# Rebuilding the gating stage of a triangle-gate and mixture-of-experts kernel: statistics in batches, roots on ScalarE, five choices

## What was changed

The statistics of B are taken in two batches of a half (24 and 40 columns) ahead of and within the first gates; the inverse root is a Sqrt on ScalarE, then a reciprocal and one refining step on VectorE, in place of a power on GpSimd. The gate writes x1 straight into `rows`, and ScalarE's copy goes. The choice goes over five batches (32 and 32 columns, then 32, 16 and 16) in place of three (64, then 28 and 36), and the rows of a batch are scattered behind it; the first choice of each half stands within its gates, the second of half 0 behind its end. The logit matmul gets 128 columns, 8 of them the router's. At the start eight weight loads are awaited first, behind the first statistics of x, and the other eight later. The FFN weights are loaded expert by expert within half 1, and the bias of the first FFN matmul is added on VectorE from a broadcast copy, in place of a one-row matmul.

```diff
-SPLIT = 28
-BATCHES = ((0, 0, NC), (1, 0, SPLIT), (1, SPLIT, NC))
-AHEAD = 7
+BATCHES = ((0, 0, 32), (0, 32, NC), (1, 0, 32), (1, 32, 48), (1, 48, NC))
+FIRST = 24
...
+                    elif 3 <= n < 3 + NE:
+                        e = n - 3
+                        sp.dma_start(W1s[:, e, :], W1v[:, e, :]).then_inc(fw_loaded, 16)
+                        sp.dma_start(W2s[:, e, :, :], W2v[:, e, :, :]).then_inc(fw_loaded, 16)
+
+            sp.dma_start(b1b, b1.rearrange("(o e) d -> o (e d)", o=1).broadcast_to([P, NE * H])).then_inc(fw_loaded, 16)
...
+            def scatter(b):
+                _, j0, j1 = BATCHES[b]
+                pool.wait_ge(s.tail_done, b + 1)
+                for j in range(j0, j1):
+                    pool.indirect_dma_start(row_dram, bass.IndirectOffsetOnAxis(ap=idx[:, j:j + 1], axis=0),
+                                            rows[:, j, :], None).then_inc(scattered[b], 16)
+
+            pool.wait_ge(s.blk_done, BANKS)
+            set_keep(32, 0)
+            scatter(0)
+            scatter(1)
+            pool.wait_ge(s.blk_done, 2 * BANKS)
+            set_keep(16, 1)
+            scatter(2)
+            scatter(3)
+            pool.wait_ge(s.tail_done, 5)
+            pool.memset(pad, 0.0).then_inc(s.pad_set, 1)
+            pool.memset(pad2, 0.0).then_inc(s.pad_set, 1)
+            pool.wait_ge(s.pad_set, 2)
+            for blank in (pad, pad2):
+                pool.memset(blank.rearrange("p (b r) -> p b r", b=HALVES)[:, :, TOK:POS + 1].bitcast(i32), 1 << 20).then_inc(s.pad_set, 1)
+            scatter(4)
 
...
+                first = [
                     (Wraw[:, 0:C], lin_w), (Wraw[:, C:2 * C], gate_w), (Wraw[:, 2 * C:], eg_w),
                     (colv[:, 0:1], col(ln_w)), (colv[:, 1:2], col(ln_b)),
+                    (bb[:, 0:C], row(lin_b).broadcast_to([P, C])), (bb[:, C:2 * C], row(gate_b).broadcast_to([P, C])),
+                    (bb[:, 2 * C:256], row(eg_b).broadcast_to([P, E])),
+                ]
...
+                second = [
                     (colv[0:C, 2:3], col(lnc_w)), (colv[C:P, 2:3], col(lnc_w)), (colv[0:C, 3:4], col(lnc_b)),
-                    (asr[0:C, :], as_w), (asr[C:P, :], as_w), (Wrs[:, :], Wr), (brb[:, :], row(br).broadcast_to([P, NE])),
-                    (bb[:, 0:C], row(lin_b).broadcast_to([P, C])), (bb[:, C:2 * C], row(gate_b).broadcast_to([P, C])),
-                    (bb[:, 2 * C:256], row(eg_b).broadcast_to([P, E])), (bb[:, 256:], row(as_b).broadcast_to([P, E])),
-                    (Mk[:, :].rearrange("p (h j) -> p h j", h=IC), z_mask.rearrange("o (p h) j u -> p (o h) (j u)", p=P)),
+                    (asr[0:C, :], as_w), (asr[C:P, :], as_w), (Wrs, Wr), (brb[:, :], row(br).broadcast_to([P, NE])),
+                    (bb[:, 256:], row(as_b).broadcast_to([P, E])),
                 ]
-                assert len(loads) == NW
-                for dst, src in loads:
-                    act.dma_start(dst, src).then_inc(s.w_loaded, 16)
...
+            def b_root(h, k):
+                act.wait_ge(s.b_var, 2 * h + k + 1)
+                nj = NB if k else FIRST
+                act.activation(bq[:, 0:nj], bvv[:, 0:nj], ACT.Sqrt).then_inc(s.b_root, 1)
+
+            def x1_root(b):
+                act.wait_ge(s.x1_var, b + 1)
+                nj = BATCHES[b][2] - BATCHES[b][1]
+                act.activation(x1q[:, 0:2 * nj], x1v[:, 0:2 * nj], ACT.Sqrt).then_inc(s.x1_root, 1)
+
...
-                    act.activation(rows[:, bass.ds(n * TG, TG), 0:D], gr[:, u, :, :], ACT.Copy).then_inc(s.x1_kept, 1)
...
+                then = {4: [lambda: b_root(h, 1)], 10: [lambda: x1_root(2 * h)], 13: [lambda: weights(2 * h)]}
...
+                    then.update({14: [lambda: x1_root(3)], 17: [lambda: weights(3)], 18: [lambda: x1_root(4)]})
+                else:
+                    then.update({18: [lambda: x1_root(1)]})
+                by_step(GH, [(0, norm_b), (1, bT_copy), (3, x1T_copy), (4, logit_copy), (0, pp_copy1)], then)
+
+            weights(4)
...
+                act.wait_ge(s.w1_sum, e + 1)
+                act.activation(W1h[:, e, 0, :], W1s[:, e, :], ACT.Copy).then_inc(s.w1_high, 1)
...
+                    {3: [first_weights], 7: [second_weights]})
...
+            def inverse(v, root, r, tmp):
+                bstep(dve.reciprocal(r, root))
+                bstep(dve.tensor_tensor(tmp, r, r, ALU.mult))
+                bstep(dve.scalar_tensor_tensor(tmp, tmp, -0.5, v, ALU.mult, ALU.mult))
+                bstep(dve.scalar_tensor_tensor(r, tmp, 1.5, r, ALU.add, ALU.mult))
+
...
+            def b_scales(h, k):
+                j0, nj = (FIRST, NB) if k else (0, FIRST)
+                mask = Mk[:, h * NC + j0:h * NC + j0 + nj]
+                dve.wait_ge(s.b_root, 2 * h + k + 1)
+                inverse(bvv[:, 0:nj], bq[:, 0:nj], brs[:, 0:nj], btmp[:, 0:nj])
+                dve.tensor_tensor(bsc[:, j0:j0 + nj], brs[:, 0:nj], mask, ALU.mult)
+                bstep(dve.scalar_tensor_tensor(btmp[:, 0:nj], bm[:, 1, 0:nj], -0.5, brs[:, 0:nj], ALU.mult, ALU.mult))
+                dve.scalar_tensor_tensor(bsh[:, j0:j0 + nj], btmp[:, 0:nj], 1.0, mask, ALU.add, ALU.mult).then_inc(s.b_ready, 1)
+
...
             for h in range(IC):
+                if h:
+                    choose(1)
                 dve.wait_ge(s.blk_copied, BANKS * (h + 1))
+                if h == 0:
+                    for v in range(4):
+                        dve.wait_ge(g_stored[v], 16 * (GROUPS // 4))
                 g0 = GH * h
-
...
+                bstep(b_stats(0, FIRST, 0))
+                b_spread(FIRST)
+                b_scales(h, 0)
+
+                def gate_b(n):
+                    g = g0 + n
+                    dve.wait_ge(s.as_done, g + 1)
+                    dve.wait_ge(g_in[g % GR], 16 * (g // GR + 1))
+                    dve.wait_ge(x_in[g % 4], 16 * (g // 4 + 1))
+                    v = ps[2 + n % 2][:, :].rearrange("p (t e) -> p t e", t=TG)
+                    dve.tensor_tensor(gr[:, g % GR, :, :], v, gr[:, g % GR, :, :], ALU.mult).then_inc(s.as_mul, 1)
+                    dve.wait_ge(s.as_mul, g + 1)
+                    if h:
+                        dve.wait_ge(scattered[0 if n < 8 else 1], 16 * 32)
+                    dve.tensor_tensor(rows[:, n * TG:(n + 1) * TG, 0:D], gr[:, g % GR, :, :], xk[:, g % 4, :, :], ALU.add).then_inc(s.x1_done, 1)
+                    dve.wait_ge(s.x1_done, g + 1)
+                    for t in range(TG):
+                        i = dve.bn_stats(x1st[:, n * TG + t, :], rows[:, n * TG + t, 0:D])
+                    bstep(i)
+                    if n < 2:
+                        b_stats(FIRST + 14 * n, FIRST + 14 * n + 14, FIRST)
+                    if n == 2:
+                        bstep(b_stats(FIRST + 28, NC, FIRST))
+                        b_spread(NB)
+                    if n == 3:
+                        b_scales(h, 1)
+                    if n == 7:
+                        x1_spread(2 * h)
+                    if n == 10:
+                        x1_scales(2 * h)
+                    if n == 11:
+                        choose(2 * h)
+                        if h:
+                            x1_spread(3)
+                    if n == 14 and h:
+                        x1_scales(3)
+
+                by_step(GH, [(0, gate_b)])
+                if h:
+                    choose(3)
+                x1_spread(4 if h else 1)
+                x1_scales(4 if h else 1)
+            choose(4)
 
...
+                dve.wait_ge(s.ft_setup, e + 2)
+                dve.scalar_tensor_tensor(W1s[:, e, :], b1b[:, e * H:(e + 1) * H], SCALE / D, ps[e % 4][:, :], ALU.mult, ALU.add).then_inc(s.w1_sum, 1)
+                if e:
+                    w1_low(e - 1)
+            w1_low(NE - 1)
...
-                        i = pe.matmul(ps[6][:, t * NE:(t + 1) * NE], x1T[:, u % 2, t, :], Wrs[:, :], start=True, stop=True)
+                        i = pe.matmul(ps[6][:, t * P:(t + 1) * P], x1T[:, n % 2, t, :], WrI[:, :], start=True, stop=True)
...
+                then = {13: [lambda: ranks(2 * h)]}
                 if h:
-
-                    pe.wait_ge(fw_loaded, 16 * 6)
-                    pe.matmul(ps[7][:, 0:2 * NE], gbn, gbM[:, :], start=True, stop=True).then_inc(s.ft_setup, 1)
-                    pe.wait_ge(s.gb_kept, 1)
-                if h:
-                    ranks(2)
-
+                    then[17] = [lambda: ranks(3)]
...
+            ranks(4)
+            pe.wait_ge(fw_loaded, 16 * NFW)
+            pe.wait_ge(s.tail, TAIL * 4 + 22)
+            pe.matmul(ps[7][:, 0:2 * NE], gbn, gbM[:, :], start=True, stop=True).then_inc(s.ft_setup, 1)
+            pe.wait_ge(s.am_done, 1)
+            for e in range(NE):
+                if e >= 4:
+                    pe.wait_ge(s.w1_sum, e - 3)
+                pe.matmul(ps[e % 4][:, :], Am[:, e, :], W1s[:, e, :], start=True, stop=True).then_inc(s.ft_setup, 1)
...
```

(229 more changed lines are left out.)

330 lines of the change are left out of this document (87 added, 243 removed).

## The program it belongs to

```
z   = layernorm(ln_c(x))                                  # x: 1 x 256 x 64 x 128, f32
ab  = sigmoid(z @ gate_w + gate_b) * (z @ lin_w + lin_b) * z_mask     # 64 channels
g   = sigmoid(z @ eg_w + eg_b)                            # 128 channels
b1  = einsum('bikc,bkjc->bijc', protein_pair, ab)
b2  = einsum('bikc,bjkc->bijc', ab, compound_pair)
x1  = x + g * (layernorm(b1 + b2) @ as_w + as_b) * z_mask # 16384 tokens of 128
t   = layernorm(x1)
logits = t @ Wr + br                                      # 8 experts, the best 2
top_p, top_idx = top_k(softmax(logits), 2); weights = top_p / top_p.sum()
xe  = layernorm(t) * ln_g[e] + ln_b[e]
y_e = gelu(xe @ W1[e] + b1[e]) @ W2[e] + b2[e]            # hidden 512
out = t + sum over the two chosen experts of weights * y_e
```

## Where the time went without the edit

| | before |
|---|---|
| median of 3 runs (lowest to highest) | 1040.82 us (1039.2 to 1045.29) |
| profiled execution, its own time | 1043.44 us |
| its span in the profile | 1041.4 us |
| PE busy | 791.3 us (76%) |
| DVE busy | 631.6 us (61%) |
| ACT busy | 583.3 us (56%) |
| POOL busy | 560.8 us (54%) |
| DMA | 124.78 MB, mean 120 GB/s |

### One profiled run, no edit

One profiled execution on the slowest core, in us unless ns is written; L12 is line 12 of the kernel. 1 busy time (PEld: TensorE's weight loads), 2 busy tenths in 40 slices (PEclk: granted clock), 3 DMA queues, 4 the chain that ended last, 5 costly groups with the idle time before them and its releaser, 6 DMA issues. The chain is left out here.

```text
span 1041.4 us, 25571 instructions
## 1 busy us (share of the span) xinstructions
PE 791.3 (76%) x7318; PEld 665.7 (64%) x7319; DVE 631.6 (61%) x2144; ACT 583.3 (56%) x1167; POOL 560.8 (54%) x581
## 2 busy tenths in 40 slices
PE   0667798687778377629278999999968899899995
PEld 0455688466668266512067877888757788787874
DVE  3555511877450588863257777878745666666663
ACT  1467752788332355231056766777646667676763
POOL 0756600443127788677725555656554555555554
PEclk9999999566579567555579999999998999999998
DMA  9497511566102244715123333333323333434441
GB/s 238 104 271 243 162 53 44 185 179 199 41 14 78 95 126 135 233 46 193 51 79 117 120 103 121 115 116 112 109 66 108 109 112 111 113 109 116 115 116 35
DMA packets 123849, 124.78 MB, mean 120 GB/s; under 512 B 22233, under 2 KB 91120, under 8 KB 123796
## 3 DMA queue, kind: packets, MB, share of 16 engines
q1 hardware_dynamic: 89476, 80.65, 27.3%
q0 software_dynamic: 15296, 34.64, 9.5%
q10 hardware_dynamic: 19024, 8.86, 3.0%
HBM read 77.40 MB, written 49.09 MB: 121 GB/s over the span
## 5 line engine op out<-in xcount | busy, mean ns | idle before, releaser
L1026 DVE TENSOR_TENSOR AB<-AB 128x512 f16<-128x512 f32 x280 | 192.1, 686 | 73.0 <-ACT AB L694 68.7
L528 POOL DMA_INDIRECT row_dram<-B x140 | 143.7, 1027 | 112.6 <-DVE B L1032 77.0
L528 POOL DMA_INDIRECT out<-B x140 | 139.6, 997 | 117.5 <-DVE B L1032 92.1
L691 ACT ACTIVATE AB<-ps 128x512 f16<-128x512 f32 x280 | 168.2, 601 | 41.2 <-PE ps L1208 40.6
L1225 PE MATMUL ps<-PPb,AB 128*128 x1120 | 185.3, 219 | 0.0
L1226 PE MATMUL ps<-PPb,AB 128*128 x1120 | 185.1, 219 | 0.0
L694 ACT ACTIVATE AB<-ps 128x512 f32<-128x512 f32 x280 | 169.2, 604 | 0.0
L1206 PE MATMUL ps<-B,PPb 128*128 128x256 f16 x560 | 154.5, 276 | 0.5 <-issue 0.5
L1207 PE MATMUL ps<-B,PPb 128*128 128x256 f16 x560 | 154.0, 275 | 0.0
L1208 PE MATMUL ps<-B,PPb 128*128 128x256 f16 x560 | 154.0, 275 | 0.0
L1228 PE MATMUL ps<-PPb,AB 128*128 x1120 | 153.9, 219 | 0.0
(11 more groups left out here) (218 smaller groups left out, 1620.9 us busy)
## 6 DMA issues: line engine op xcount, KB each, us to landing
B<-row_dram SPq DMA_DIRECT2D x70, 264.0 KB
B<-row_dram SPq DMA_DIRECT2D x70, 136.0 KB
rows<-in_x SPq DMA_DIRECT2D x32, 256.0 KB, 5.3
rows<-in_L_conv_protein_pair SPq DMA_DIRECT2D x16, 512.0 KB, 4.9
g_dram<-work ACTq DMA_DIRECT2D x32, 256.0 KB, 3.3
work<-g_dram SPq DMA_DIRECT2D x32, 256.0 KB, 2.8
ABT<-in_x SPq DMA_DIRECT2D x32, 256.0 KB, 3.0
ABT<-in_L_conv_protein_pair SPq DMA_DIRECT2D x16, 512.0 KB, 4.8
```

The source lines that it names most:

```text
L528: pool.indirect_dma_start(out_rows if second else row2_dram, bass.IndirectOffsetOnAxis(ap=Rw[:, u, b, at:at + 1].bitcast(u32), axis=0), Rw ...
L691: act.activation(Hp[:, hs, 0, :], ps[HB[hs]][:, :], ACT.Gelu, scale=1.0 / SCALE)
L1026: dve.tensor_tensor(Hp[:, hs, 1, :], Hf[:, q, :], Hp[:, hs, 0, :], ALU.subtract).then_inc(h_parts[q], 1)
```

## Expected

Between the x stage and the tiles, chains in which one engine waits for another were taken to bound the kernel. Savings of 6 + 12 + 16 + 12 = 46 us gave 995 us, between 970 and 1020.

## On the chip

The kernel now needs 1.6% less time.

| | before | after |
|---|---|---|
| median | 1042.63 us | 1026.59 us |
| lowest to highest | 1039.2 to 1045.29 us | 1021.31 to 1029.2 us |
| profiled execution, its own time | 1043.44 us | 1021.31 us |
| its span | 1041.4 us | 1019.3 us |

The ratio is 0.9842, with a 95% interval of 0.9806 to 0.9877. The change is a gain of 16 us, where 46 us had been forecast; the range from 970 to 1020 us missed it.

The account below looks back on a forecast made before the run.

Parts of the forecast that it names:

- The start: Before PE's first x transposition: awaiting eight weight loads behind four groups of statistics, instead of 17 before any, saves 6 us.
- Half 0: Gating of half 0: choice split, ACT's 10.0 us stall and small operations go, batched statistics cost 7 us; 12 us saved.
- Half 1: Gating of half 1: GpSimd's powers behind scatters no longer delay PE, though three choices stay on DVE; 16 us saved.
- the folding of the FFN weights: First FFN weight matmuls: bias matmul goes, 16 us of PE, but DVE sums and ACT copies replace it; 12 us saved.
- The way in which it was to end slower: Both halves: DVE's in-order choices stall ACT and PE, ScalarE function changes cost more; 15 us longer each, 1052 us; slower 0.05.

## Afterwards

### Why the prediction was wrong

**The main cause.** The change was forecast to save 46 us and saved 16, because its new step order ties ScalarE and TensorE to each other within each step of the gating. Before, ScalarE copied the transposed x1 four steps and the logits six steps behind the norm, and TensorE's logit matmul ran five steps behind; the change put them at three, four and four. ScalarE then waits in a step for matmuls of the same step, and its next norm, which TensorE needs, stands behind that wait. A step of half 0 takes the sum of both engines' parts, 8.1 us on average, where it took 5.5. With only the three distances put back, the changed kernel took 982.74 us in place of 1026.59. With the distances left and only ScalarE's 2.0 us copy moved into its wait for TensorE, it took 996.41 us. The second of these runs adds no distance and removes no work, so the order alone is worth 30 us.

The Trainium skill, page "PSUM — Partial Sum Buffer", section "Engine vs sequencer instructions", says that the queues of ScalarE, VectorE and GpSimd are strictly first in, first out, and that matmuls start and complete in program order. The trace agrees: ScalarE sat 3.07 us at the copy of x1, with 2.0 us of copying behind it that ran in that place once it was moved ahead.

**The start: forecast 6 us saved.** VectorE was to await eight weight loads behind its first statistics, and not 17 ahead of them. TensorE's first matmul of the block stage came at 141.2 us before and at 130.6 to 136.6 in five profiles of kernels with the new start, on average 7.1 us earlier. With the batched statistics of B, TensorE's wait ahead of its first transposition of B goes from 5.8 to 8.3 us, so that it came at 174.9 to 180.9 us in place of 183.0, on average 4.5 us earlier. The step holds, as far as one profile of the kernel before can show.

**Half 0: forecast 12 us saved, measured 9.9 us lost.** This is the step that failed. It added up what goes (the choice at the end of the half, with ScalarE's wait of 10.0 us for it, and small operations of each group, less 7 us for the batched statistics) and did not follow in which step each engine waits for the other. The saving at the end is in the trace: from the last transposition of B to half 1's first it took 64.4 us after the change and 85.1 before. The steps ahead of it lost more, 107.3 us for 76.6. With the distances put back, the stretch from the first transposition of B in half 0 to that in half 1 takes 139.1 us, against 161.8 before the change. The lock-step took 32.6 us, from 139.1 to 171.7, and the whole kernel with the distances put back saves 60 us, more than the 46 that had been forecast.

**Half 1 and the folding of the FFN weights: forecast 16 and 12 us saved, measured 23.0 together.** The sum came near, by another path. In both kernels the first tile waits for GpSimd's 64 scatters of half 1, which start with the end of the half's first choice and follow each other every 1.26 us (0.96 busy and 0.30 between), some 81 us in all. The scatters start 16.8 us sooner behind half 1's first transposition (68.4 us for 85.2), and from the first scatter to the first tile it takes 90.1 us for 96.3, as GpSimd has no powers between them any more (1.67 us each before). The folding of the weights did end far earlier, at 478 us for 508, but VectorE then waits 26.6 us for the tile's rows, as it had waited 17.8 us before the change: the 12 us were taken off the wrong path. With the cost of the bias matmuls put back, the kernel took 1025.34 us against 1026.59, no difference. With the first choice of half 1 moved two groups ahead the scatters started 5.1 us earlier and the first tile came 4.0 us earlier, both counted from half 1's first transposition; the kernel took 1021.07 us, too near to tell apart by its time alone.

The lock-step costs in half 1 too: with the distances put back the scatters start 56.9 us behind the first transposition, in place of 68.4.

**The way in which it was to end slower.** In-order waits of ScalarE and TensorE were named, but at the five choices, and with the changes between roots and sigmoids. ScalarE's function tables are loaded 13 times in place of 3, at 1.28 us each, but the kernel with the moved copy has all 13 and its half 0 is 19.3 us shorter than before the change. The Trainium skill, page "ScalarE: Activation LUTs", section "What ACT_TABLE_LOAD costs", gives about 1283 ns for the load, and the rows show 1283.

What stays open is how the savings in half 0 split among ScalarE's removed copy, the removed small operations and the moved choice; no run took them apart.

### What to carry to other kernels

When a software pipeline is rewritten, write down for each pair of engines which step's result is awaited in which step: a consumer at the same distance as its producer, ahead of independent work in its own stream, can turn two engines that overlap into one loop, and the busy times do not show it. Look then for what ends last at the next stage: if a fixed chain follows from one early event, here 64 scatters behind one choice, only that event's time counts, and work that ends ahead of the chain costs nothing there.

### What the runs showed of the hardware that was not expected

A shorter pause came with a higher clock, and more was gained than its length. With TensorE paused 3.4 us in each step, the matmuls with as_w took 1.91 us, those of the lower clock level (1.2 GHz), and the granted clock of half 0's gating was 0.66. With ScalarE's copy moved, the pause was mostly 1.6 us, the same matmuls mostly took 1.12 us, near what they take at the upper level (1.03 us), and the granted clock was 0.81. So moving 2.0 us of copying took 2.7 us off the mean step (8.1 to 5.4). The Trainium skill, page "TensorE: Matmul & The Clock Gate", section "HAM oscillation — how this bites in real kernels", tells of a kernel in which a wait for DMA between short groups of matmuls throws the clock back in each round; these two traces agree, with 1.91 us a group behind pauses of 3.4 us and 1.12 us behind pauses of 1.6 us. The pause is not all of it: before the change TensorE never paused over 1.6 us at a time between 209 and 260 us, and the granted clock there was only 0.61. No run shows why.

The logit matmul of 128 columns costs little more than the one of 8 columns did, 1.06 us a group at the upper level against 0.96, and 1.92 against 1.85 at the lower.
